# First phase of a two-phase transformer block: k and probabilities placed by small DMAs, bias moved into xT, expert products spread over the batches, new orders of work

## The edit

- k is copied in one instruction into a plain tile kT, and four DMAs of SyncE a batch put its quarters into kTm. The probabilities are transposed in one instruction into pTc, and four DMAs a batch put its quarters into pT.
- The output bias is added when xT is copied; what it adds to q, k and v is taken off again through qkvcol. xT has five buffers, and xb is gone.
- The expert products run one per batch, in the first eight steps that finish a batch, and SyncE loads w1 and w2 in four pairs. Tables are made a piece a step.
- The two norm scalings of a step on GpSimd become one chain over eight columns.
- The steps have new orders and reach four batches ahead (before: two on TensorE, three elsewhere). Where the phases meet, and for the first turn of the second phase, the order is written out, with the second batch's work in it. There the instructions are those of the second phase's body as before.

```diff
         soft.load(Batch(0, 0))
         soft.load(Batch(0, 1))
         start(sp, [*soft.signals, *squared.signals])
-        for o in range(2, 6):
-            soft.load(Batch(0, o))
-            soft.store_xn(Batch(0, o - 2))
-        for i in range(NB // 2 - 3):
-            for o in two:
-                soft.load(Batch(i, o + 6))
-                soft.store_xn(Batch(i, o + 4))
-                soft.store(Batch(i, o))
-        for o in range(NB - 2, NB):
-            soft.store_xn(Batch(0, o))
-        for o in two:
-            squared.load_x(Batch(0, o))
+        for o in range(-3, NB - 3):
+            if o + 5 < NB:
+                soft.load(step(o + 5))
+            soft.store_xn(step(o + 3))
+            if o + 2 >= 0:
+                soft.place_k(step(o + 2))
+            if o >= 0:
+                soft.place_probs(step(o))
+            if 0 <= o + 1 < E // 2:
+                prep.load_experts(o + 1)
+            if o >= 3:
+                soft.store(step(o - 3))
+        for k in two:
+            squared.load_x(step(k))
         soft.all_xn_stored()
-        for o in two:
-            squared.load_xn(Batch(0, o))
-        for o in range(NB - 6, NB - 2):
-            soft.store(Batch(0, o))
-        for o in range(NB - 2, NB):
-            soft.store(Batch(0, o))
+        for k in two:
+            squared.load_xn(step(k))
+        soft.place_k(step(NB - 1))
+        soft.place_probs(step(NB - 3))
+        soft.store(step(NB - 6))
+        for o in (NB - 2, NB - 1):
+            soft.place_probs(step(o))
+            soft.store(step(o - 3))
+        for o in (NB - 3, NB - 2, NB - 1):
+            soft.store(step(o))
         soft.all_stored()
...
         prep.first_in(pe)
         soft.zeros_in(pe)
         prep.pe_column()
-        soft.pe_step(Batch(0, -3))
-        soft.pe_step(Batch(0, -2))
-        soft.pe_step(Batch(0, -1))
+        for o in range(-4, NB - 3):
+            product = None
+            if 0 <= o < E:
+                product = lambda b, e=o: prep.pe_expert_product(e, b)
+            soft.pe_step(step(o), product)
...
-        prep.pe_experts()
-        soft.pe_step(b0)
-        for i in range(IN_LOOP):
-            for o in (1, 2):
-                soft.pe_step(Batch(i, o))
-        s13, s14, s15, s16 = after_loop
-        soft.pe_step(s13)
+        soft.x_bank_free(pe)
+        squared.pe_xT(b0)
+        soft.project_v(step(NB - 1))
+        soft.scores(step(NB - 1))
+        soft.values(step(NB - 3))
+        soft.k_bank_free(pe)
+        squared.pe_qkv(b0, 0)
+        soft.output(step(NB - 3))
         soft.q_bank_free(pe)
-        prep.pe_expert_bias(0, 2)
-        soft.k_bank_free(pe)
-        squared.pe_xT(b0)
-        soft.scores(s15)
-        prep.pe_expert_bias(2, 1)
+        squared.pe_qkv(b0, 1)
+        soft.values(step(NB - 2))
         soft.v_bank_free(pe)
-        squared.pe_qkv(b0, 0)
-        soft.values(s14)
+        squared.pe_qkv(b0, 2)
+        soft.output(step(NB - 2))
         soft.s_bank_free(pe)
-        squared.pe_qkv(b0, 1)
-        squared.pe_qkv(b0, 2)
-        soft.output(s14)
         squared.pe_qkv(b0, 3)
-        prep.pe_expert_bias(3, E - 3)
-        soft.pe_step(s15)
+        soft.values(step(NB - 1))
+        soft.output(step(NB - 1))
+        prep.pe_expert_bias(0, E)
+        squared.pe_xT(b1)
         prep.tables_in(pe)
         squared.pe_turn_qk(b0, 0)
         squared.pe_turn_qk(b0, 1)
-        squared.more_banks(bank[0:2])
         squared.pe_scores(b0, 0)
-        squared.pe_y1T(b0)
-        squared.pe_logits(b0)
+        squared.pe_qkv(b1, 0)
+        squared.pe_qkv(b1, 1)
+        prep.bias_in(pe)
         squared.pe_state(b0, 0)
-        squared.pe_rank(b0)
-        squared.pe_xT(Batch(0, 1))
+        squared.pe_fq(b0, 1)
+        squared.pe_qkv(b1, 2)
         soft.banks_free(pe)
         squared.more_banks(bank[6:8])
-        squared.pe_body(b0, begun=True)
+        squared.pe_scores(b0, 1)
...
+        squared.pe_rank(b1)
+        squared.pe_xT(Batch(1, 0))
+        squared.pe_turn_qk(b1, 0)
+        squared.pe_turn_qk(b1, 1)
+        squared.pe_bias(b0)
+        squared.pe_out(b0)
...
-        for o in range(-3, 1):
-            soft.act_step(Batch(0, o))
-        for i in range(IN_LOOP):
-            for o in (1, 2):
-                soft.act_step(Batch(i, o))
+        soft.act_step(step(-4))
+        prep.columns_in(act)
+        for o in range(-3, NB - 3):
+            soft.act_step(step(o))
...
-        soft.pool_step(Batch(0, -3))
-        soft.pool_step(Batch(0, -2))
...
-        soft.pool_step(Batch(0, -1))
+        soft.pool_step(step(-2))
...
-        soft.pool_step(b0)
-        for i in range(IN_LOOP):
-            for o in (1, 2):
-                soft.pool_step(Batch(i, o))
...
+        for o in range(-1, NB):
+            soft.pool_step(step(o))
...
         prep.dve_zero()
         soft.zeros_in(dve)
         prep.first_in(dve)
-        soft.dve_step(Batch(0, -3))
         prep.dve_column()
-        soft.dve_step(Batch(0, -2))
-        soft.dve_step(Batch(0, -1))
+        for o in range(-3, 0):
+            soft.dve_step(step(o))
         prep.rest_in(dve)
-        prep.dve_tables()
-        prep.dve_experts()
-        soft.dve_step(b0)
-        for i in range(IN_LOOP):
-            for o in (1, 2):
-                soft.dve_step(Batch(i, o))
-        s13, s14, s15, s16 = after_loop
-        soft.dve_step(s13)
-        soft.dve_step(s14)
-        for c in range(TT):
-            squared.dve_qkv(b0, c)
-        soft.dve_step(s15)
-        prep.dve_expert_bias()
+        for o in range(NB - 1):
+            read = table = None
+            if 2 <= o < E + 2:
+                read = lambda e=o - 2: prep.dve_expert_product(e)
+            if o < E + TT + 1:
+                table = lambda k=o: prep.dve_table(k)
+            soft.dve_step(step(o), read, table)
...
-    B_PB, B_C, B_M = bank[5], bank[1], bank[6:8]
-    first_loaded, rest_loaded, experts_loaded = sem("first_loaded"), sem("rest_loaded"), sem("experts_loaded")
+    c32 = m["c32"]
+    B_PB, B_C, B_M = bank[5], bank[5], bank[4]
...
         act.dma_start(*early).then_inc(first_loaded, 16)
         for to, src in rest:
             act.dma_start(to, src).then_inc(rest_loaded, 16)
-        for e in range(0, E, 2):
-            act.dma_start(w1T[:, e:e + 2], t["w1T"][:, e:e + 2]).then_inc(experts_loaded, 16)
-            act.dma_start(w2[:, e:e + 2], t["w2"][:, e:e + 2]).then_inc(experts_loaded, 16)
+    def load_experts(pair):
+        e = slice(2 * pair, 2 * pair + 2)
+        nc.sync.dma_start(w1T[:, e], t["w1T"][:, e]).then_inc(experts_loaded[pair], 16)
+        nc.sync.dma_start(w2[:, e], t["w2"][:, e]).then_inc(experts_loaded[pair], 16)
     def first_in(eng):
     def pe_column():
         nc.tensor.matmul(B_PB[:, 0:1], opT[:], m["bcol"][:, 2:3], start=True, stop=True).then_inc(pb_full, 1)
+        pe.wait_ge(pb_ready, 1)
+        for k in range(3):
+            nc.tensor.matmul(B_PB[:, k + 1:k + 2], m["ipT"][:, k * D:(k + 1) * D], m["pbcol"][:], start=True, stop=True).then_inc(pb_full, 1)
     def dve_column():
         dve.wait_ge(pb_full, 1)
         nc.vector.tensor_tensor(m["pbcol"][:], B_PB[:, 0:1], m["bcol"][:, 3:4], ALU.add).then_inc(pb_ready, 1)
-        dve.wait_ge(pb_ready, 1)
-    def pe_experts():
-        for e in range(E):
-            if e % 2 == 0:
-                pe.wait_ge(experts_loaded, 16 * E)
-            if e >= 2:
-                pe.wait_ge(m_read, e - 1)
-            for c in range(FC):
-                last = nc.tensor.matmul(B_M[e % 2][:, 0:D], w1T[:, e, c, :], w2[:, e, c, :],
-                                        start=(c == 0), stop=(c == FC - 1))
-            last.then_inc(m_full, 1)
-        pe.wait_ge(m_read, E)
-        pe.wait_ge(pb_ready, 1)
+        dve.wait_ge(pb_full, 4)
+        nc.vector.tensor_scalar(m["qkvcol"][:], B_PB[:, 1:4], -1.0, None, ALU.mult).then_inc(pb_ready, 1)
+        dve.wait_ge(pb_ready, 2)
+        nc.vector.tensor_tensor(m["qkvcol"][:, 0:2], m["qkvcol"][:, 0:2], m["bcol"][:, 0:2], ALU.add).then_inc(pb_ready, 1)
+        dve.wait_ge(pb_ready, 3)
+    def columns_in(eng):
+        eng.wait_ge(pb_ready, 3)
+    def pe_expert_product(e, b):
+        pe.wait_ge(experts_loaded[e // 2], 32)
+        m["product_bank"](pe, b)
+        for c in range(FC):
+            last = nc.tensor.matmul(B_M[:, 0:D], w1T[:, e, c, :], w2[:, e, c, :], start=(c == 0), stop=(c == FC - 1))
+        last.then_inc(m_full, 1)
...
+    def dve_table(k):
+        if k < E:
+            dve.wait_ge(b1pad_zeroed, 1)
+            nc.vector.tensor_copy(b1pad[:, k, :, k::E], b1T[:, k].unsqueeze(2).broadcast_to([P, FC, TT])).then_inc(b1pad_ready, 1)
+        elif k < E + TT:
+            c = k - E
             nc.vector.tensor_tensor(rope[:, 0, c, :], trig[:, 0, c, :], nw[:], ALU.mult).then_inc(rope_ready, 1)
             for h in range(2):
```

(302 more changed lines are left out.)

137 lines of the change are left out of this document (79 added, 58 removed).

## The computation

```python
xn = layernorm(x)
x + attn(xn) + ffn(xn)

# attn: 16 heads of 8, RMS norm and rotary positions on q and k, over 512 positions
pattern = square(scores / 8) * causal
attn = xn + (pattern @ v) @ Wo.T

# ffn: softmax attention over the FIRST axis (16 positions), 4 heads of 32
y1 = ln(xn + mha(xn)) * ln1_g + ln1_b
# eight experts, the best one per row, with a capacity of 1024 rows per expert;
# w1 and w2 have no nonlinearity between them
ffn = ln(y1 + moe(y1)) * ln2_g + ln2_b
```

## The kernel as it stood

| quantity | before |
|---|---|
| time, median of 3 runs | 767.25 us (766.67 to 768.26) |
| the profiled execution: time, span | 771.39 us, 769.4 us |
| busy: PE, DVE, POOL, ACT | 681.1, 650.2, 495.5, 451.5 us |
| granted TensorE clock, mean | 0.957 |
| moved by DMA | 36.60 MB |

### One profiled run, no edit

One profiled execution on the slowest core, in us unless ns is written; L12 is line 12 of the kernel. 1 busy time (PEld: TensorE's weight loads), 2 busy tenths in 40 slices (PEclk: granted clock), 3 DMA queues, 4 the chain that ended last, 5 costly groups with the idle time before them and its releaser, 6 DMA issues.

```text
span 769.4 us, 24159 instructions
## 1 busy us (share of the span) xinstructions
PE 681.1 (89%) x9042; PEld 429.1 (56%) x9042; DVE 650.2 (85%) x1708; ACT 451.5 (59%) x977; POOL 495.5 (64%) x666
## 2 busy tenths in 40 slices
PE   3587777788649999999999999999999999999994
PEld 1466555566524656555555655655565565555553
DVE  1468888886846899999999999999999999999983
ACT  2448888886344656556565655556565565656641
POOL 5126667665654685856868576686857668686752
PEclk9799999999958999999999999999999999999997
DMA  8302222223030101012020201202020120201000
GB/s 283 123 14 73 71 81 84 83 57 100 25 83 2 44 2 56 9 51 58 2 57 3 57 15 43 57 3 56 2 58 17 41 57 3 57 2 29 16 2 28
DMA packets 42211, 36.60 MB, mean 48 GB/s; under 512 B 1744, under 2 KB 34544, under 8 KB 42096
## 3 DMA queue, kind: packets, MB, share of 16 engines
q1 hardware_dynamic: 40320, 29.37, 13.5%
q10 hardware_dynamic: 1776, 5.70, 2.3%
HBM read 22.48 MB, written 12.58 MB: 46 GB/s over the span
## 4 chain that ended last, share of the span: by engine, by line
PE 64%; DVE 4%; issue 2%; ACT 1%; POOLq 0%; POOL 0%; DVEq 0%
PE bank L1243 13%; PE bank L1143 9%; PE bank L1196 8%; PE bank L1124 6%; PE bank L1171 6%; PE bank L1155 3%; PE bank L1205 2%; PE bank L1250 2%; PE bank L1158 2%; PE bank L1191 2%; PE bank L1131 2%; PE bank L1187 2%; PE bank L1219 2%; DVE acc L1625 2%; PE bank L1118 1%
## 5 line engine op out<-in xcount | busy, mean ns | idle before, releaser
L1425 POOL TENSOR_SCALAR_AFFINE_SELECT pat<-pat 128x512 f32<-128x512 f32 x256 | 207.6, 846 | 133.6 <-ACT pat L1351 127.4
L1351 ACT ACTIVATE pat<-bank 128x512 f32<-128x512 f32 x256 | 132.1, 603 | 88.5 <-PE bank L1143 87.6
L1243 PE MATMUL bank<-mexp,y1T 128*128 128x512 f32 x256 | 127.6, 612 | 2.2 <-DVE acc L1625 2.2
L1625 DVE SCALAR_TENSOR_TENSOR acc<-bank,w,acc 128x128 f32<-128x128 f32 x448 | 121.3, 337 | 0.4 <-DVE acc L1625 0.2
L1243 PEld LDWEIGHTS bank<-mexp,y1T 128*128 128x128 f32 x256 | 43.5, 189 | 68.8 <-issue 38.4
L1143 PE MATMUL bank<-qm,b_kT 32*32 32x128 f32 (+3 forms) x2048 | 75.9, 444 | 2.4 <-ACT b_kT L1342 2.4
L1362 ACT ACTIVATE fqT<-bank 128x512 f32<-128x512 f32 x96 | 36.8, 437 | 59.2 <-PE bank L1155 59.2
L1196 PE MATMUL bank<-pat,vm 128*32 128x128 f32 x2048 | 69.6, 277 | 0.0
L1196 PEld LDWEIGHTS bank<-pat,vm 128*32 128x32 f32 x2048 | 53.9, 110 | 9.8 <-issue 9.7
L1171 PEld LDWEIGHTS bank<-qkv,fk 128*128 128x128 f32 x384 | 46.6, 191 | 22.2 <-issue 22.2
L1449 POOL TENSOR_TENSOR t<-qn,rope 128x256 f32<-128x256 f32 x64 | 58.6, 946 | 0.0
(11 more groups left out here) (152 smaller groups left out, 1474.6 us busy)
## 6 DMA issues: line engine op xcount, KB each, us to landing
xs<-x_dram SPq DMA_DIRECT2D x16, 256.0 KB
xn_scratch<-xn SPq DMA_DIRECT2D x16, 256.0 KB
y_scratch<-y SPq DMA_DIRECT2D x16, 256.0 KB
b_xs<-x_dram SPq DMA_DIRECT2D x16, 256.0 KB, 4.3
b_xn<-xn_scratch SPq DMA_DIRECT2D x16, 256.0 KB, 4.1
b_y<-y_scratch SPq DMA_DIRECT2D x16, 256.0 KB, 3.2
out_dram<-outs SPq DMA_DIRECT2D x16, 256.0 KB, 2.5
w1T<-w1T_dram ACTq DMA_DIRECT2D x4, 512.0 KB, 10.5
```

The lines of the kernel that those rows point to most:

```text
L1243: nc.tensor.matmul(to[:], y1T[b.parity][:, c * P:(c + 1) * P], mexp[:, half * 512:(half + 1) * 512], start=True, stop=True)\
L1351: nc.scalar.activation(pat[c % 2][:, g * GA:(g + 1) * GA, :].rearrange("p j q -> p (j q)"), src[:], ACT.Square, scale=1.0 / DA).then_inc(s ...
L1425: nc.gpsimd.affine_select(out=heads, in_=heads, compare_op=ALU.is_ge, fill=zero, base=0, pattern=[[0, GA], [1, P]], channel_multiplier=-1) ...
L1625: nc.vector.scalar_tensor_tensor(out=acc[e % 2][:, c, :], in0=src[:, k * D:(k + 1) * D], scalar=w[b.parity][:, c, e:e + 1], in1=prior, op0 ...
```

## Expected

The prediction took TensorE to become the bound of the first phase, at 8.6 us a batch. Batches, start and phase meeting summed as 767 - 21 - 11 - 9 = 726 us, between 708 and 748.

## Measured

The kernel now needs 2.6% less time.

The changed kernel takes 747.88 us (median of 4, 747.69 to 749.64), the kernel before beside it 767.75 us: a ratio of 0.9739, 95% interval 0.9719 to 0.9759. It is faster by 20 us. The forecast was 41 us, and 747.88 us lies just inside the upper end of its range, with half the forecast gain.

The account below looks back on a forecast made before the run.

Parts of the forecast that it names:

- the time of a batch: First phase: a batch falls from 10 us to 8.6 us with TensorE as the bound; 15 intervals give 21 us less.
- the start: Pipeline filling: expert products and tables spread over later steps, pipeline two stages further; 11 of some 15 us less.
- the place where the phases meet: Between first and second phase, TensorE worked 7.43 of 20 us; a second batch's work fills part: 9 us less.
- the danger: First phase: eight transfers a batch queue in order, landing 5.7 us each; step 12 us, kernel 786 us; chance of slower 0.06.
- One transpose over 128 partitions: VectorE, first phase: one replaces four quarter transposes of 701 ns, estimated at 0.7 us, saving 2.1 us a batch.
- The expert products: TensorE, first phase: they come in eight steps, an estimated 1.2 us each.

## Review

### Why the prediction was right in its direction and wrong in its size

The kernel became faster, as forecast, but by 20 us in place of 41 us. Of the three terms of the forecast, the time of a batch missed by 7.0 us, the start by 7.2 us and the place where the phases meet by 10.0 us.

**The main cause: the queue that does the new work became the limit.** The change moves 2.1 us a batch from VectorE and 2.0 us from ScalarE to DMAs, and this relief is there: from 100 to 120 us VectorE is busy 13.12 us (before 16.57) and ScalarE 12.26 us (before 16.35). A batch takes 9.27 us and no longer 10.21 us; which parts of the change give this was not tried one by one. It did not fall further because SyncE now issues eleven DMAs a batch, one after the other, most of them at about 0.6 us. From 80 to 140 us issues hold it for 48.5 of 60 us, and for 7.7 us it waits for ScalarE's norm. TensorE stands at the end of this queue: from 50 to 180 us it waited 14.1 us until the probabilities had been placed and 4.2 us until k had been. With the same bytes moved, the batch follows the number of issues:

| DMA issues a batch | us per batch | time, us | kernel before beside it |
|---|---|---|---|
| 5 (each placement in one DMA) | 8.26 | 733.06 | 770.82 |
| 11 (the change) | 9.27 | 747.88 | 767.75 |
| 19 (each placement in eight DMAs) | 12.78 | 812.99 (one execution) | 770.82 |

The kernel with five issues is 37.8 us faster than the kernel before, near the 41 us of the forecast, and the batches alone give 29.2 us of it where 21 us were forecast; it leaves out that the quarters go to blocks of their own, and serves as a measurement alone. Not all of its gain over the change need be SyncE's time. Between first and last output TensorE's granted clock is 1.00 there and 0.96 with the change, and for the same instructions TensorE is busy 107.57 us in place of 113.59 us. Up to 6.0 of the 15.2 us between the two go with the clock, and whether the shorter waits keep it up was not tried.

With 19 issues SyncE never waits: the batch is as long as its issues. With 11 two limits stand close together: the sum of the issues, 7.6 to 8.4 us in the three steps read, and a loop in which ScalarE's norm lets SyncE go, SyncE issues load, store and four placements, these land, and only then ScalarE copies the next k and does the next norm (10.6 us in the turn shown). Opening the loop alone helps less. With two buffers of the staged k the kernel took 740.0 us and 9.08 us a batch, as the sum is close behind: issues then hold SyncE for 53.0 of 60 us and it waits 3.0 us. With the k placements ahead of the load it took 742.3 us and 9.14 us a batch, and there the sum is not the limit: SyncE still waits 7.2 of 60 us, and TensorE waits 16.9 us in 130 for the probabilities, whose placements stand behind SyncE's own wait for the scores. By the ratios to the kernel before the two are 1.3% and 0.9% below the change. Cutting the issues to five is worth 2.3%, and the loop, 8.6 us in that trace, is then what is left, with TensorE close behind it.

The Trainium skill, in "Perfetto Trace Analysis", section "What 'DMA-bound' means", lists the sequencer that issues the DMAs among the things that a kernel can be bound on: its track is then solid DMA slices. The trace with 19 issues agrees, with 13.1 us of issues in a step of 13.4 us. The Trainium skill names large descriptors there as what matters; here the rows were 2 KB in all three kernels, and what helped was fewer instructions for the same rows.

**The step that failed, in the batch term.** The prediction said that TensorE becomes the bound, at 8.6 us a batch and 21 us less in all. Measured were 14.0 us less. TensorE was not the bound: with the change it is busy 113.59 of the 139.1 us between first and last output, with its work unchanged and five issues a batch took 8.26 us, and in the changed kernel's trace it runs a step without an expert product in 7.6 us (from 146.0 to 153.6 us), 0.4 us of waiting among them. The transfers were named as the danger, but by their landing, at 5.7 us each, with a step of time for each. Issuing all eight stood there with 0.6 us (11.4 us plus issue made 12 us), and in the forecast with nothing. Its price could be read off the kernel before, where SyncE's load, its xn store and its y store hold the queue for about 0.6 us each:

```profile
103.86 0.63 SPq L604 DMA_DIRECT2D xs<-x_dram  x1
104.53 0.58 SPq L608 DMA_DIRECT2D xn_scratch<-xn  x1
108.01 0.57 SPq L616 DMA_DIRECT2D y_scratch<-y  x1
```

Eleven at 0.6 us are 6.6 us at the least, in one ordered queue; 7.6 to 8.4 us were measured. The landing of one placement was shorter than priced, 3.5 us for kTm and 2.0 us for pT; from the first issue of four to the last landing it was 5.3 and 3.9 us (medians).

**The start: -11 us forecast, -3.8 us measured.** The same loop already sets the filling of the pipeline: ScalarE's norms begin at 26.6, 35.5, 44.5 and 54.5 us, 9 to 10 us apart. By this reading two stages more of it eat most of what the removed block of expert products gives. With the loop opened by two buffers the first output comes at 45.1 us in place of 48.9 us, so this accounts for half of the miss; the other half stays open.

**Where the phases meet: -9 us forecast, +1.0 us measured.** This is the largest of the three misses, and its cause is shown only in part. That a second batch's work fills the gap was right in form only. Before, TensorE waited 11.8 us there for the rotated q and k. The change puts 7.2 us of expert bias products into this wait; before they lay among the matmuls of the last steps, ahead of the last output, so they count in this stretch only now. Then comes a new wait of 7.6 us, for qm, which stands behind the last normalization of the first phase on ScalarE, and this behind GpSimd and VectorE. With qm ahead of it that wait is 2.66 us, but 2.64 us come back as the next wait and the time is 747.38 us, which cannot be told from the change's own. What else holds this stretch is only read, not tried: TensorE also waits 2.9 us for the first xn of the second phase, whose load SyncE issues before the last placement of k.

**What held.** One transpose over 128 partitions takes 705 ns against an estimate of 0.7 us. The expert products cost 0.9 us a batch where 1.2 us was estimated. The danger of a slower kernel did not come true at eleven issues; at nineteen it did.

### What to carry to other kernels

Moving work from a compute engine to DMAs moves it to the engine that issues them: count the issues of a step, multiply by the length of one on the issuing queue's timeline in the kernel at hand, and set the sum beside the step, before thinking of landing times and bytes. A queue that carries loads, stores and hand-overs in one order also ties them together, so look for a loop that passes through it; and when two limits are nearly equal, undoing either alone shows little (0.9% and 1.3% here). A wait at a stage boundary that is filled with other work is not gained if that work only lay in other gaps before.

### What the runs showed of the hardware

- An issue holds SyncE for about 0.6 us, much the same for 32, 64 and 256 KB: the median is 0.59 us for placements of 32 and of 64 KB, 0.63 to 0.67 us for the loads and stores of 256 KB, 0.52 us for k in one DMA of 256 KB. The probabilities in one DMA of 256 KB are the exception, with 1.06 us, and single placements held it for up to 2.6 us; why is open. The Trainium skill says in "Perfetto Trace Analysis", section "DMA Instruction — HWDGE (DVE, Sync)", that this span of the profile does not hold the moving of the data; the trace agrees, as 256 KB of k were issued in 0.52 us and had landed 4.84 us after that issue began.
- One of the four DMAs of 64 KB of k landed 3.5 us after its issue began (median), one of eight of 32 KB after 3.0 us, the single one of 256 KB after 4.8 us. Splitting shortened the single landing and not the hand-over: from the first issue to the last landing four took 5.3 us and eight 7.8 us (medians).
- GpSimd's power over eight columns took 1793 ns (mean, 80 to 160 us of the changed kernel), over four 1008 and 1019 ns before: joining the two chains saved the short instructions around it, and about 0.2 us of the power itself.
